# Normalising the last two token groups on ScalarE, and a new order of the tail

## What was changed

On ScalarE the last two groups are normalised by `normalise(g, j)`, as the first ones are, and the VectorE function `normalise_tiles` and its semaphore go; VectorE makes the `shift` that the ScalarE form needs. Silu, products, high parts and the sums' scaling are put in another order on ScalarE; on VectorE `apply_gate` of the last right quarter comes ahead of the last `accumulate`, and `multiply` and `lo_norm` change places; on GpSimd the two roots come ahead of `lo_prod(0)` and `lo_prod(1)`; on TensorE `down` and `gate_up` alternate more finely.

```diff
         @block.gpsimd
             pool.wait_ge(gated_ready, STEPS + 1)
             accumulate(STEPS - 1, slice(Q, N))
-            lo_prod(0)
-            for k in range(2):
-                reciprocal_root(LN2 + 1 + k)
-            for k in BY_POOL[1:]:
+            for k in BY_POOL:
+                if k in (0, 1):
+                    reciprocal_root(LN2 + 1 + k)
                 lo_prod(k)
...
         @block.scalar
             silu(0)
+            silu(1)
             hi_prod(0)
-            silu(1)
             silu(2)
+            hi_prod(1)
+            normalise(LN2 + 1, 0)
+            normalise(LN2 + 1, 1)
             silu(3)
-            hi_prod(1)
+            hi_prod(2)
+            hi_norm(LN2 + 1)
+            normalise(LN2 + 2, 0)
+            normalise(LN2 + 2, 1)
             silu(4)
-            hi_norm(LN2 + 1)
+            hi_prod(3)
+            hi_norm(LN2 + 2)
             silu(5)
-            hi_prod(2)
-            hi_norm(LN2 + 2)
-            hi_prod(3)
             hi_prod(4)
-            hi_prod(5)
-            silu(6)
-            for k in range(7, K):
+            for k in range(6, K):
                 silu(k)
                 hi_prod(k - 1)
-                if k in (9, 10):
-                    scale_sum(k - 9)
+                if k in (8, 10):
+                    scale_sum((k - 8) // 2)
             hi_prod(K - 1)

         @block.vector
-            def normalise_tiles(g):
-
-                dve.wait_ge(rstd_ready, g + 1)
-                for i in GROUPS[g]:
-                    nc.vector.tensor_scalar(xn[:, i, :], turned_tile(g, i), mv[:, i, 0:1], rstd[:, i:i + 1],
-                                            ALU.subtract, ALU.mult).then_inc(norm_ready, 1)
...
             apply_gate(STEPS - 1, left)
+            apply_gate(STEPS - 1, right)
             dve.wait_ge(acc_last, 1)
             dve.wait_ge(gated_ready, STEPS)
             accumulate(STEPS - 1, left)
-            apply_gate(STEPS - 1, right)
             multiply(0)
             layernorm_stats(LN2 + 1)
             multiply(1)
             layernorm_stats(LN2 + 2)
-            normalise_tiles(LN2 + 1)
+            normalise(LN2 + 1)
             multiply(2)
-            normalise_tiles(LN2 + 2)
+            normalise(LN2 + 2)
+            multiply(3)
             lo_norm(LN2 + 1)
-            multiply(3)
             multiply(4)
+            lo_norm(LN2 + 2)
             multiply(5)
-            lo_norm(LN2 + 2)
             multiply(6)

         @block.tensor
-                if g > LN2:
-                    pe.wait_ge(norm_ready, GROUPS[g].stop - GROUPS[LN2].stop)
-                else:
-                    pe.wait_ge(norm_act_ready, GROUPS[g].stop - TPH)
+                pe.wait_ge(norm_act_ready, GROUPS[g].stop - TPH)
...
             gate_up(5)
+            down(0)
             turn_norm(LN2 + 1)
-            down(0)
             down(1)
+            gate_up(6)
             turn_norm(LN2 + 2)
-            for k in range(6, 9):
-                gate_up(k)
             down(2)
+            gate_up(7)
             down(3)
+            gate_up(8)
+            down(4)
             gate_up(9)
             gate_up(10)
-            down(4)
             down(5)
             gate_up(11)
```

More of the change, by code:

```diff
@@ L160, in xattn_ffn_program @@
         norm_act_ready = sem("norm_act_ready")
-        norm_ready = sem("norm_ready")
         nh_ready = sem("nh_ready")
```

## The computation

```python
x = x + _L0_xattn_ref(_layernorm(x, axis=-1), ctx_512, itok_BxS2xS_0_7, proj_in, proj_out)
x = x + _L0_ffn_ref(_layernorm(x, axis=-1), w_gate, w_up, w_down)

def _L0_ffn_ref(x, w_gate, w_up, w_down):      # weights are int32, HIDDEN = 384, DIM = 128
    gate = jnp.einsum('bsd,hd->bsh', x, wg)    # wg, wu, wd = weights / 127
    up = jnp.einsum('bsd,hd->bsh', x, wu)
    h = jax.nn.silu(gate) * up
    return jnp.einsum('bsh,dh->bsd', h, wd)
```

## Where the time went without the edit

| what | value |
| --- | --- |
| median of 3 runs | 75.83 us (75.5 to 75.91) |
| the profiled execution | 75.5 us, span 73.7 us |
| TensorE (PE) busy | 69.5 us, 94% of the span |
| VectorE (DVE) busy | 59.8 us, 81% |
| GpSimd (POOL) busy | 51.3 us, 70% |
| ScalarE (ACT) busy | 49.2 us, 67% |
| granted TensorE clock, mean | 0.997 of full speed |
| chain that ended last | PE 93%, DVE 2%, ACT 1%, POOL 1% |

### Profiler output for the unedited kernel

How to read it: one execution, slowest core, us unless ns; L and a number is a source line. 1 busy time by engine, 2 the same in 40 slices (tenths; PEclk the granted TensorE clock), 3 DMA queues, 4 the chain that set the end, 5 groups by cost and what they waited for, 6 DMA issues and landing times.

```text
span 73.7 us, 1258 instructions
## 1 busy us (share of the span) xinstructions
PE 69.5 (94%) x365; PEld 58.5 (79%) x365; DVE 59.8 (81%) x138; ACT 49.2 (67%) x106; POOL 51.3 (70%) x58
## 2 busy tenths in 40 slices
PE   2999899999999999999999999999999999999960
PEld 2778568888887888888887888878889998999940
DVE  0109799999999999987649999979988799976570
ACT  1627989595997876867885355498873365987710
POOL 5335999049996649899959465949995477685900
PEclk9999999999999999999999999999999999999998
DMA  0899999950000000000000000000000000000224
GB/s 6 272 351 321 298 362 351 422 213 0 0 0 0 0 0 18 0 0 0 0 0 0 0 0 0 9 0 4 0 0 0 0 0 0 0 9 0 71 71 142
DMA packets 3462, 5.38 MB, mean 73 GB/s; under 512 B 384, under 2 KB 1664, under 8 KB 3456
## 3 DMA queue, kind: packets, MB, share of 16 engines
q1 hardware_dynamic: 3168, 5.05, 19.7%
q10 hardware_dynamic: 288, 0.26, 1.2%
HBM read 4.78 MB, written 0.52 MB: 72 GB/s over the span
## 4 chain that ended last, share of the span: by engine, by line
PE 93%; DVE 2%; ACT 1%; POOL 1%; issue 0%; POOLq 0%
PE hid L820 13%; PE hid L824 12%; PE hid L821 12%; PE outp L824 12%; PE outp L821 12%; PE outp L820 12%; PE gate_ps L816 5%; PE outp L746 4%; PE tr_ps L776 2%; PE tr_ps L755 1%; PE chl_ps L821 1%; PE tr_ps L793 1%; PE chl_ps L820 1%; PE chl_ps L824 1%; DVE hl L631 1%; PE hid L833 1%
## 5 line engine op out<-in xcount | busy, mean ns | idle before, releaser
L473 ACT ACTIVATE hh<-hid 128x512 fp32r<-128x512 f32 x32 | 19.1, 600 | 9.7 <-PE hid L824 8.4
L631 DVE SCALAR_TENSOR_TENSOR hl<-hid,hh 128x512 fp32r<-128x512 f32 x32 | 21.7, 680 | 1.8 <-ACT hh L473 1.8
L357 POOL TENSOR_TENSOR acc<-acc,gated 128x512 f32<-128x512 f32 (+1 forms) x14 | 17.3, 1233 | 7.1 <-DVE gated L642 6.7
L820 PE MATMUL hid<-nh,weh 128*128 128x512 f32 x30 | 12.3, 409 | 0.4 <-DVE hl L631 0.4
L824 PE MATMUL outp<-hl,weh 128*128 128x512 f32 (+1 forms) x32 | 12.3, 384 | 0.0
L821 PE MATMUL outp<-hh,wel 128*128 128x512 f32 (+1 forms) x32 | 12.3, 384 | 0.0
L820 PE MATMUL outp<-hh,weh 128*128 128x512 f32 (+1 forms) x32 | 12.3, 383 | 0.0
L821 PE MATMUL hid<-nh,wel 128*128 128x512 f32 x30 | 11.7, 391 | 0.0
L824 PE MATMUL hid<-nl,weh 128*128 128x512 f32 x30 | 11.7, 391 | 0.0
L642 DVE TENSOR_TENSOR gated<-outp,gbc 128x512 f32<-128x512 f32 (+1 forms) x15 | 9.9, 663 | 0.8 <-PE outp L824 0.7
L467 ACT ACTIVATE gbc<-gate_ps 128x512 f32<-128x512 f32 x16 | 9.5, 595 | 1.0 <-PE gate_ps L816 1.0
(11 more groups left out here) (111 smaller groups left out, 148.2 us busy)
## 6 DMA issues: line engine op xcount, KB each, us to landing
we<-w_experts SPq DMA_DIRECT2D x6, 256.0 KB, 6.0
wf<-w_ffn SPq DMA_DIRECT2D x1, 576.0 KB, 7.6
cw<-ctx_kt SPq DMA_DIRECT2D x2, 256.0 KB, 5.1
ids<-ids_kt SPq DMA_DIRECT2D x2, 256.0 KB, 5.5
xt<-x_tok SPq DMA_DIRECT2D x2, 256.0 KB, 5.8
out_feat<-res SPq DMA_DIRECT2D x4, 128.0 KB, 1.7
we<-w_experts ACTq DMA_DIRECT2D x2, 128.0 KB, 3.0
xf<-x_feat SPq DMA_DIRECT2D x2, 128.0 KB, 2.8
```

The source lines that it names most:

```text
L357: nc.gpsimd.tensor_tensor(a, before, gated[:, n % 2, c], ALU.add).then_inc(acc_done, 1)
L473: nc.scalar.activation(hh[:, m % HR, :], hid[m % HB][:, :], ACT.Relu).then_inc(hh_ready, 1)
L631: nc.vector.scalar_tensor_tensor(out=hl[:, m % HR, :], in0=hid[m % HB][:, :], scalar=0.0, in1=hh[:, m % HR, :].bitcast(f32), op0=ALU.max, ...
L820: nc.tensor.matmul(dst, wh, xh, start=start, stop=False)
```

## Timing with the edit

Slower: a run takes 1.1% more time than it did.

| kernel | median | ratio to before, 95% interval |
| --- | --- | --- |
| before | 75.64 us (7 runs) | |
| after, first timing | 76.55 us (7 runs) | 1.0113 (1.0077 to 1.0150) |
| after, timed again on another occasion | 76.42 us (12 runs), before 75.90 us (17 runs) | 1.0068 (1.0036 to 1.0100) |

The change makes the kernel slower, by 0.7% to 1.1%. A ratio is formed from undisturbed runs alone, so it isn't exactly the quotient of the medians.

A forecast was written before the change was run, and what follows sets the result against it. TensorE was taken to bound the tail; late normalised tiles from ScalarE stall gate_up(6), and the 0.5 us lost there stays: 75.83 + 0.5 = 76.3 us, range 75.9 to 76.7.

The forecast's parts named there:

- TensorE bounds the tail: In the tail TensorE issues one 256-column matmul every 0.12 us; the chain of waits that ended last is 93% TensorE.
- An order can give back 0.1 to 0.2 us at most: On TensorE, a better order saves only the 0.13 us gap before the first half-size group's transposes plus some issue time.
- The times of the chain: Shift near 61.2, two ScalarE tiles near 62.1, rounded group near 63.1, low half near 63.5, gate_up(6) with transposes near 64.2.
- What it moves is the normalising ... to ScalarE: Last two token groups: a tile takes 0.48 us on ScalarE, 0.40 on VectorE; two tiles done near 62.1 against 61.6.
- silu(3) and hi_prod(2): On ScalarE, behind the two tiles with hi_norm, each about 0.35 us, so the rounded group is there near 63.1.
- After that ScalarE and VectorE keep ahead of TensorE: Behind gate_up(6) and both transposes, the 0.5 us lost is neither made up nor enlarged.
- The strongest way to the other side, the low part behind the root: Product 0's low part behind the root and earlier multiply(1) give shift near 60.8; old gap closes, time 75.7 us.

## Review

### Why the prediction was right or wrong

The forecast was 76.3 us, slower by 0.5 us through a wait at `gate_up(6)`, with a range of 75.9 to 76.7. Measured were 76.55 us beside 75.64 us for the kernel before, a ratio of 1.0113 (1.0077 to 1.0150), and in a second timing 1.0068 (1.0036 to 1.0100). The stretch in which it was lost, from the start of the first `gate_up` matmul to the start of the last matmul of `down(11)` (the tail below), took 14.58 us in place of 13.96, 0.62 us more. The side, the place and nearly the size were right; the part of the change that was blamed does not decide by itself, and two errors in its chain of times cancelled.

- **TensorE bounds the tail: right. An order can give back 0.1 to 0.2 us at most: not contradicted.** Every kernel that was run has TensorE going at 0.12 us a matmul outside of a few waits and the steps behind them. No kernel with any part of the change had a shorter tail than the 13.96 us of the kernel before; the nearest had 14.06.
- **The times of the chain: near, in part by luck.** Counted from the first `gate_up`, the two tiles were to be ready at 5.27 us and were at 5.20, and the high part at 6.3 us and was at 6.12. `gate_up(6)` was to stall 0.3 to 0.4 us for the high part; from step to step it took 0.44 us in place of 0.12, 0.32 too long. That this fits although the high part came 0.15 us sooner is luck: TensorE started 0.14 us behind the end of the high part, for which the forecast had nothing. For the low half the forecast had 0.1 to 0.2 us more; it was 0.06 us at the matmul and 0.10 us in the step behind it. `gate_up(6)` with both transposes was to cost 0.5 us, and cost 0.54 (the second matmul behind them starts 7.54 us into the tail in place of 7.00).
- **"What it moves is the normalising ... to ScalarE" as the cause: wrong as a cause by itself.** With VectorE normalising again and all else as changed, the tail took 14.55 us against 14.57: no gain. With the old TensorE list back and ScalarE normalising it took 14.92 us. Only with both undone did it fall, to 14.27 us. The prediction set late tiles against early ones and didn't ask what the other new lists would do with early ones. With just one `down` between the transposes and `gate_up(6)`, that stalls too: with the first five lines of the new TensorE list alone put into the kernel before, whose tiles are early, `gate_up(7)` started 0.24 us later. And on VectorE the first group's low part now stands behind `multiply(3)`: with VectorE normalising the high part was finished at 5.98 us into the tail in place of 6.12, and the low part still began at 6.15 us, as in the changed kernel. Nor did silu(3) and hi_prod(2), which the forecast put ahead of the high part, hold it back in the changed kernel by more than a few hundredths: it began at 62.33 us from the start of the span, and the transposes were over at 62.29.
- **"After that ScalarE and VectorE keep ahead of TensorE": wrong by 0.09 us.** Near the end `down(10)` gets its low part only 0.07 us ahead of its matmul, and the step behind takes 0.21 us in place of 0.12; VectorE makes that low part in 0.65 us beside an addition on GpSimd (0.52 us before, 0.42 us for the next one, which runs alone). With this the tail lost 0.62 us and not 0.5; the mean of the first timing, 0.85 us of 75.64, is more than the tail shows, but its interval begins at 0.58 us.
- **The strongest way to the other side, the low part behind the root: it went the wrong way.** Roots first were to bring the shift at 60.8; alone in the kernel before, that order made the first tile 0.12 us later and the tail 0.10 us longer, since `lo_prod(0)` then runs beside the second group's small addition on VectorE and stretches it from 0.17 to 0.55 us.

**The main cause** is that TensorE reaches `gate_up(6)` before its operand. The way from the statistics through tile, transposes, high and low part is what it waits for there. The change makes it longer (the tiles begin 0.29 us later and take 0.09 us more, 0.38 us in all) and at the same time takes away what TensorE did meanwhile (`down(0)`, and the second transposes). The low part ends 6.57 us into the tail in place of 6.19, and TensorE takes it at 6.63. Of the 0.62 us, 0.30 go when both the engine and the TensorE list are put back, and nothing goes when the engine alone is (14.57 to 14.55). The other 0.31 us sit in the smaller moves, which act on the same chain: putting the first group's low part back ahead of `multiply(3)` then gave 0.12 us (14.27 to 14.15), and GpSimd's new order costs 0.10 us by itself (13.96 to 14.06). If the two add up, 0.09 us is left; the trace suggests for it the high part standing behind `hi_prod(2)` on ScalarE (it begins 5.62 us into the tail, against 5.46 with the old ScalarE list and the same GpSimd order), but that was not tried alone. The 0.12 and the 0.10 us were measured with VectorE normalising and the old TensorE list; what the same moves cost inside the changed kernel was not tried. All these parts are read from the tail of one profile each; the device times don't tell the kernel with both parts undone (ratio 1.0064) from the changed one (1.0068).

VectorE's small addition (variance plus a constant, 128x2 elements) takes 0.17 us alone; with the old GpSimd order the first group's took 0.44 us beside the subtraction `lo_prod(0)`, with the new one the second group's took 0.55 us beside it. On this the Trainium skill says under "SBUF — State Buffer", section "Who interferes with whom", that VectorE and GpSimd share a pair of SBUF ports, which an instruction holds until it ends, and that a `tensor_scalar` on SBUF can need that pair. By that rule the addition waits out the subtraction; the traces agree, with the addition's end 0.02 to 0.03 us behind that of the subtraction. They also show what is spared: `multiply`, which reads one operand from PSUM, took 0.41 us beside a GpSimd subtraction and 0.42 us while GpSimd was idle.

### What to carry to other kernels

When an engine that is never idle gets a new order, list for each operand the way back (transposes, high part, low part: here about 1.3 us from the transposes' start to the low part's end) and the work that stands between the two ends; the order is good only where that work is longer. A part of a change that is undone alone and gives nothing is not thereby innocent: here the tail stayed long with either of two parts undone (14.55 and 14.92 us), and only undoing both took back half of the loss. And measure a stretch between two fixed instructions: it repeated to 0.01 us in two profiles of the same kernel, where the start of that stretch lay 0.75 us apart, more than the effect.

### What the runs showed that I had not expected

- A VectorE addition on 128x2 elements took 0.17 us alone and 0.44 to 0.55 us beside a GpSimd subtraction, and which of two additions was hit changed with GpSimd's order. The `shift` of the second group, also 128x2 elements, took 0.68 us beside a GpSimd subtraction in the changed kernel, where that of the first took 0.15. VectorE's subtraction of two SBUF operands for `down(10)` took 0.65 us beside a GpSimd addition, the next one 0.42 us.
- A TensorE list that suits one set of ScalarE and VectorE lists can be worse with another than any part foretells: the new TensorE list cost 1.21 us in the kernel before (15.17 against 13.96) and 0.28 us with the new lists around it (14.55 against 14.27).
- Right behind a matmul of `gate_up(6)` that had waited, the next step took 0.19 to 0.22 us in place of 0.12 (in the changed kernel 63.05 after 62.86, 63.45 after 63.23).
